# When a routed feed-forward layer fetches its next blocks: rows gathered three blocks ahead instead of five

## The chip, the cores and the metric

One Trainium2 chip, one of its cores. The time is that of one execution on the device, in microseconds (us). The kernel before was timed three times: 1807.56 us median, 1802.42 to 1807.95.

## The reference

Four layers over an activation `x` of 8 x 256 rows of 256 numbers (2048 rows). Each has an attention to a context and a feed-forward part, both with a residual. The feed-forward parts of layer 0 and layer 2 are mixtures of eight experts; they are the ones the change touches. Layer 0 takes the best expert of each row (width 1024), layer 2 the best two (width 512):

```python
x = x + _L0_xattn_ref(...)
x = x + _L0_ffn_ref(_layernorm(x), gate_w, w1, b1, w2, b2)   # 8 experts, best 1, width 1024
x = x + _L1_xattn_ref(...)
x = x + _L1_ffn_ref(...)
x = x + _L2_xattn_ref(...)
x = x + _L2_ffn_ref(_layernorm(x), Wg, bg, W1, b1, W2, b2)   # 8 experts, best 2, width 512
x = x + _L3_xattn_ref(...)
x = x + _L3_ffn_ref(...)

# an expert layer, per row:
#   expert e:  y_e = gelu(x @ w1[e] + b1[e]) @ w2[e] + b2[e]
#   layer 0:   out = p_top * y_top ;  layer 2:  out = sum over the best two of gate_c * y_c
```

## The kernel before, in words

The whole program is one stream per engine, written by hand: each stage (`Setup`, attention 0, `Experts` "e0", and so on to the last feed-forward) appends its instructions to TensorE (PE), VectorE (DVE), ScalarE (ACT), GpSimd (POOL) and SyncE (SP), and named semaphores order them. No scheduler moves anything. `Seat.wait_ge(flag, n)` puts a wait into an engine's stream, and leaves it out where the same engine has already waited for as much.

The class `Experts` (line 837) makes both expert stages. The normalized rows are first stored to a scratch tensor in DRAM (`normed_h`). The rows are then sorted by expert into blocks of 128 rows, of which some are padding: 23 blocks in e0, 39 in e2 (`nt`). A block belongs to one expert. For block i, counting from 0:

- POOL gathers its 128 rows of 256 numbers (128 KB) from `normed_h` with an indirect DMA into `xs[i % 3]` (line 1211). There are three such buffers.
- PE turns it (`turn_pe`, line 982: two transposes into bank 6 or 7). The end of this raises `xt_t`, which is also what frees the buffer for the gather of block i + 3.
- DVE copies the transposed block to SBUF (`turn_dv`, line 1191).
- PE multiplies with the first weights (`up_pe`, line 997: 32 matmuls in e0, 16 in e2), ACT applies the bias and gelu (line 1016), PE multiplies with the second weights (`down_pe`, line 947: 16 and 8 matmuls).
- DVE adds the second bias into `ys[i % 3]` (line 1164) and raises `yc`.
- POOL scatters the 128 result rows to a second scratch tensor (`given_y`, line 1206), again with an indirect DMA.

PE's order in the loop is up(i+1), turn(i+2), down(i), then up(i+2), turn(i+3), down(i+1), and so on (lines 923 to 928). SP streams the expert weights of later blocks all the while (lines 1220 and 1228): two transfers of about 1 MB for each block in e0, two of about 0.5 MB in e2. POOL's stream is gathers and scatters alone, in a fixed order.

Of the kernel before, what the change touches and what calls it, by code (L numbers as in the profile page):

```python
# [240 lines left out]
class Norm:  # L241
# [146 lines left out]
    def po(self, g):  # L388
        for j in range(4):
            self.factor(g, j)  # L390
# [446 lines left out]
class Experts:  # L837
# [355 lines left out]
    def po(self, g):  # L1193
        k, n = self.k, self.n
        self.fence.pass_(g, "po")
        self.norm.po(g)
        g.wait_ge(self.named, 1)
        g.wait_ge(self.stored, 4)
        for i in range(5):
            self.gather(g, i)  # L1200
        g.wait_ge(self.named, 2)
        for i in range(self.nt):
            if i + 5 < self.nt:
                self.gather(g, i + 5)
            g.wait_ge(self.yc, i + 1)
            g.e.indirect_dma_start(out=self.y, out_offset=bass.IndirectOffsetOnAxis(ap=self.place[:, i:i + 1], axis=0),
                                   in_=self.ys[i % 3], in_offset=None).then_inc(self.ay[i % 3].sem, 16)

    def gather(self, g, i):
        g.wait_ge(self.xt_t, i - 2)  # L1210
        g.e.indirect_dma_start(out=self.xs[i % 3], out_offset=None, in_=self.h,
                               in_offset=bass.IndirectOffsetOnAxis(ap=self.source[:, i:i + 1], axis=0)).then_inc(self.ax[i % 3].sem, 16)

# [1443 lines left out]
```

## Time and profile before

| | |
|---|---|
| median of three runs | 1807.56 us |
| the profiled execution's own time | 1807.56 us |
| its span in the profile | 1805.8 us |
| PE busy | 1565.6 us, 87% |
| DVE, ACT, POOL busy | 1058.7, 906.8, 390.6 us |
| mean granted TensorE clock | 0.941 |
| e0's blocks on PE, by start | 287.8 to 456 us |
| e2's blocks on PE, by start | 1480.5 to 1632 us |

The span is the time between the first and last instruction that the profile records; the 1.8 us around it belong to the execution and not to any engine. A timeline row gives start, duration, engine, line, operation, what it writes and reads, how many instructions were merged, and in brackets how long the engine had been idle and what ended that. For POOL the duration of an indirect DMA is that of making its descriptors, not that of the transfer.

### The profile page before, as it was taken

To read this page: it belongs to the slowest core of one execution; us is meant where nothing else is said; L and a number is where in the kernel's file an instruction comes from. 1 tells how busy PE (TensorE), PEld (TensorE's weight loads), DVE (VectorE), ACT (ScalarE), POOL (GpSimd) and SP (SyncE) were. 2 spreads that over 40 slices of the span, in tenths; PEclk is the share of its full clock that TensorE was granted. 3 is DMA by queue.
4 is the path that set the end of the run, shared out by engine and by line. 5 is a ranking of instruction groups with operands and counts; after the bars stand their busy time and mean duration, and the time that the engine had idled before them with its cause. 6 is when DMAs were issued, how large, how long until landed. Compare 5 with 4: busy or idle time off the path is not lost.

```text
span 1805.8 us, 27818 instructions
## 1 busy us (share of the span) xinstructions
PE 1565.6 (87%) x9882; PEld 1188.7 (66%) x9890; DVE 1058.7 (59%) x2954; ACT 906.8 (50%) x2034; POOL 390.6 (22%) x488
## 2 busy tenths in 40 slices
PE   7999965999489999999858699999999689995566
PEld 5777645999357766667535666677766378994444
DVE  7767744111556667666567755555555644225887
ACT  4888831333156666666539455555555102333366
POOL 1000012222232333332240100000000115543734
PEclk9999977999799999999968899999999889997879
DMA  5000047998300000000000200000000149993001
GB/s 167 1 2 1 2 140 291 325 328 280 120 6 7 7 7 7 7 1 1 1 1 1 82 12 7 7 7 7 1 1 1 59 147 309 359 337 104 1 12 36
DMA packets 57496, 143.92 MB, mean 80 GB/s; under 512 B 8208, under 2 KB 35088, under 8 KB 51088
## 3 DMA queue, kind: packets, MB, share of 16 engines
q1 hardware_dynamic: 49296, 123.80, 19.5%
q0 software_dynamic: 5952, 16.26, 2.7%
q10 hardware_dynamic: 2112, 2.10, 0.4%
q8 instruction: 79, 1.29, 0.3%
q14 instruction: 57, 0.47, 0.1%
HBM read 127.72 MB, written 14.42 MB: 79 GB/s over the span
## 4 chain that ended last, share of the span: by engine, by line
PE 70%; DVE 16%; ACT 6%; issue 4%; POOL 3%; DMA 2%; POOLq 1%; SPq 0%; DVEq 0%; ACTq 0%
PE bank L997 8%; PE bank L1425 8%; PE bank L947 8%; PE bank L1479 7%; PE bank L1492 6%; PE bank L1466 5%; PE bank L1429 5%; PE bank L1409 3%; PE bank L669 3%; PE bank L1831 2%; PE bank L685 2%; PE bank L700 2%; ACT p1f L1547 1%; PE bank L2044 1%; PE bank L606 1%
## 5 line engine op out<-in xcount | busy, mean ns | idle before, releaser
L1676 DVE TENSOR_REDUCE small<-bank 128x1 f32<-128x512 f32 x128 | 82.4, 686 | 108.7 <-PE bank L1479 108.7
L1672 DVE CUSTOM_DVE_ANT_0 p1f<-bank,p1f 128x512 f32<-128x512 f32 x128 | 83.2, 687 | 80.9 <-PE bank L1479 80.9
L1550 ACT ACTIVATE p2f<-bank,small 128x512 f32<-128x512 f32 x128 | 86.9, 684 | 86.2 <-DVE small L1676 86.2
L399 POOL TENSOR_SCALAR rs<-mv 128x4 f32<-128x4 f32 x16 | 3.6, 226 | 569.8 <-DVEq L229 554.1
L741 ACT ACTIVATE l<-l,small 128x256 f32<-128x256 f32 x256 | 108.9, 502 | 32.5 <-DVE small L807 32.1
L1547 ACT ACTIVATE p1f<-p1f,small 128x512 f32<-128x512 f32 x128 | 91.2, 714 | 67.5 <-DVE small L1672 67.2
L1016 ACT ACTIVATE e2a<-bank,WB 128x128 f32<-128x128 f32 x156 | 44.6, 369 | 158.8 <-PE bank L997 99.7
L807 DVE CUSTOM_DVE_ANT_0 l<-bank,small 128x256 f32<-128x256 f32 x256 | 90.8, 421 | 13.4 <-PE bank L685 12.5
L1425 PE MATMUL bank<-WA,HT 128*128 128x256 f32 x384 | 94.1, 389 | 4.9 <-DVE p1f L1617 4.9
L1561 ACT ACTIVATE p2f<-bank 128x512 f32<-128x512 f32 x128 | 75.2, 598 | 40.5 <-PE bank L1466 39.0
L1016 ACT ACTIVATE e0a<-bank,WB 128x128 f32<-128x128 f32 x128 | 36.6, 368 | 96.6 <-PE bank L997 96.6
L206 POOL TENSOR_TENSOR small<-small,nhalf 128x8 f32<-128x8 f32 x48 | 80.3, 1672 | 4.0
L1561 ACT ACTIVATE p1f<-bank 128x512 f32<-128x512 f32 x128 | 74.1, 589 | 13.2 <-PE bank L1466 13.2
L1425 PEld LDWEIGHTS bank<-WA,HT 128*128 128x128 f32 x384 | 71.0, 195 | 14.7 <-DVE p1f L1617 5.6
L997 PEld LDWEIGHTS bank<-e2a,WB 128*128 128x128 f32 x624 | 75.6, 192 | 5.6 <-issue 3.7
L997 PE MATMUL bank<-e2a,WB 128*128 128x128 f32 x624 | 76.2, 275 | 2.9 <-DVE e2a L1191 2.9
L1466 PE MATMUL bank<-ident,p1f 128*128 128x128 f32 x512 | 75.0, 275 | 3.4 <-ACT p1f L1561 2.2
L1466 PEld LDWEIGHTS bank<-ident,p2f 128*128 128x128 f32 x512 | 60.8, 141 | 23.6 <-ACT p2f L1561 13.3
L1466 PEld LDWEIGHTS bank<-ident,p1f 128*128 128x128 f32 x512 | 59.8, 141 | 24.5 <-ACT p1f L1561 17.4
L1479 PE MATMUL bank<-p1f 64*128 64x512 f32 x256 | 73.1, 641 | 2.1 <-ACT p1f L1528 2.1
L1466 PE MATMUL bank<-ident,p2f 128*128 128x128 f32 x512 | 74.7, 275 | 0.0
L1479 PE MATMUL bank<-p2f 64*128 64x512 f32 x256 | 73.6, 641 | 1.1 <-ACT p2f L1550 1.1
(414 smaller groups left out, 3822.0 us busy)
## 6 DMA issues: line engine op xcount, KB each, us to landing
WB<-in_L2pack SPq DMA_DIRECT2D x39, 514.0 KB
WB<-in_L2pack SPq DMA_DIRECT2D x39, 512.0 KB
WB<-in_L0pack SPq DMA_DIRECT2D x16, 1028.0 KB
WB<-in_L0pack SPq DMA_DIRECT2D x16, 1024.0 KB
e0a<-in_L0pack SPq DMA_DIRECT2D x7, 1028.0 KB
e0a<-in_L0pack SPq DMA_DIRECT2D x7, 1024.0 KB
e2a<-given_y SPq DMA_DIRECT2D x8, 512.0 KB, 6.5
WB<-in_ctx ACTq DMA_DIRECT2D x4, 512.0 KB
```

Of the source, the lines that this page charges most:

```text
L741: ins = a.e.activation(P[:, h * 256:(h + 1) * 256], P[:, h * 256:(h + 1) * 256], ACT.Exp, scale=-1.0, bias=self.mx[:, m + h:m + h + 1])
L807: ins = v.e.tensor_tensor_reduce(P[:, h * 256:(h + 1) * 256], k.bank(x)[:, h * 256:(h + 1) * 256], self.causal[:, h, :], -1.0, 3.0e38, ALU ...
L947: ins = t.e.matmul(y[:, 0:256], self.gb[i % 2][:, c, :], w[:, self.n1 + c * 256:self.n1 + (c + 1) * 256], start=c == 0, stop=c == nf - 1)
L997: ins = t.e.matmul(bk[:, j * 128:(j + 1) * 128], w[:, c * ff + ft * 128:c * ff + ft * 128 + 128], self.xT[i % 2][:, c, :], start=c == 0, s ...
L1425: ins = t.e.matmul(bk[:, i * 256:(i + 1) * 256], x[:, c, i * 128:(i + 1) * 128], w[:, c, at], start=c == 0, stop=c == 1)
L1429: ins = t.e.matmul(bk[:, i * 256:(i + 1) * 256], w[:, c, hg * 256 + i * 128:hg * 256 + (i + 1) * 128], x[:, c, :], start=c == 0, stop=c == 1)
L1466: ins = t.e.transpose(T[:, j * 128:(j + 1) * 128], self.P[u % 4][:, j * 128:(j + 1) * 128], k.ident[:, :])
L1479: t.e.matmul(k.bank(i % 2), self.Q[g % 2][rows, c, a * 128:(a + 1) * 128], self.K[g % 2][rows, c, :], start=True, stop=True).then_inc(self ...
L1492: ins = t.e.matmul(k.bank(4)[64 * o:64 * o + 64, c * 256:c * 256 + 256], self.V[g % 2][:, j, h * 64:(h + 1) * 64], self.PT[n % 2][o][:, j, ...
L1547: ins = a.e.activation(P, P, ACT.Exp, scale=-1.0, bias=self.mx[:, m:m + 1], accum_out=self.sm[:, m:m + 1])
L1550: ins = a.e.activation(P, k.bank(x), ACT.Exp, bias=self.mx[:, m:m + 1], accum_out=self.sm[:, m:m + 1])
L1561: a.e.activation(self.PT[u // 4 % 2][o][:, :, h * 128:(h + 1) * 128], k.bank(2 + u % 2).rearrange("p (k n) -> p k n", k=4), ACT.Copy).then ...
```

## The change

Five gathers ahead of the loop become three, and in iteration i of the loop POOL issues the gather of block i + 3 instead of block i + 5. The wait of a gather for the turn that frees its buffer was in the helper; it now stands in the loop only. It is the same requirement: the gather of block b waits until block b - 3 is turned.

```diff
         g.wait_ge(self.named, 1)
         g.wait_ge(self.stored, 4)
-        for i in range(5):
+        for i in range(3):
             self.gather(g, i)
         g.wait_ge(self.named, 2)
         for i in range(self.nt):
-            if i + 5 < self.nt:
-                self.gather(g, i + 5)
+            if i + 3 < self.nt:
+                g.wait_ge(self.xt_t, i + 1)
+                self.gather(g, i + 3)
             g.wait_ge(self.yc, i + 1)
             g.e.indirect_dma_start(out=self.y, ...)   # the scatter of block i
 
     def gather(self, g, i):
-        g.wait_ge(self.xt_t, i - 2)
         g.e.indirect_dma_start(out=self.xs[i % 3], ...)
```

What stands in POOL's stream at the start of stage e2, before. `normed_h` is the scratch tensor of normalized rows, `e2a` the stage's SBUF, `given_y` the scratch tensor of results; L1211 is a gather, L1206 a scatter:

```order
245 L399 TENSOR_SCALAR rs<-mv 128x4
246 L400 TENSOR_TENSOR rs<-rs,nhalf 128x4
247 L1211 DMA e2a<-normed_h,e2a 128x256 x6
248 L1206 DMA given_y<-e2a 9088x256
249 L1211 DMA e2a<-normed_h,e2a 128x256
250 L1206 DMA given_y<-e2a 9088x256
```

The same place of the changed kernel, where the scatter has become L1207:

```order
249 L399 TENSOR_SCALAR rs<-mv 128x4
250 L400 TENSOR_TENSOR rs<-rs,nhalf 128x4
251 L1211 DMA e2a<-normed_h,e2a 128x256 x4
252 L1207 DMA given_y<-e2a 9088x256
253 L1211 DMA e2a<-normed_h,e2a 128x256
254 L1207 DMA given_y<-e2a 9088x256
```

Six gathers (blocks 0 to 5) stood ahead of the first scatter, and now four (blocks 0 to 3). After that, one gather and one scatter alternate in both. So the gather that follows the scatter of block j was that of block j + 6 and is now that of block j + 4. Stage e0 shows the same: before,

```order
24 L400 TENSOR_TENSOR rs<-rs,nhalf 128x4
25 L1211 DMA e0a<-normed_h,e0a 128x256 x6
26 L1206 DMA given_y<-e0a 4992x256
27 L1211 DMA e0a<-normed_h,e0a 128x256
28 L1206 DMA given_y<-e0a 4992x256
```

and changed:

```order
24 L400 TENSOR_TENSOR rs<-rs,nhalf 128x4
25 L1211 DMA e0a<-normed_h,e0a 128x256 x4
26 L1207 DMA given_y<-e0a 4992x256
27 L1211 DMA e0a<-normed_h,e0a 128x256
28 L1207 DMA given_y<-e0a 4992x256
```

The streams of PE, DVE, ACT and SP are the same in both kernels.

## Rows read from the trace of the kernel before

**Rows 1.** The page's 40 slices of TensorE and of the DMA engines.
```profile
PE   7999965999489999999858699999999689995566
...
DMA  5000047998300000000000200000000149993001
```
**Rows 2.** Busy time by stretch: window, length, engines, granted clock, DMA share, GB/s.
```profile
300.00:440.00 140.00, 140.00 (x967) 132.00 (x966) 30.79 (x77) 44.83 (x157) 36.29 (x37) 1.00 0.96 337
1480.00:1500.00 20.00, 16.60 (x118) 15.22 (x119) 9.72 (x12) 4.94 (x18) 7.79 (x8) 1.00 0.58 189
1520.00:1600.00 80.00, 80.00 (x556) 75.49 (x555) 25.24 (x49) 25.16 (x88) 46.67 (x44) 1.00 0.97 355
```
**Rows 3.** Chain that ended last, one block of e2: start, length, what.
```profile
1568.47 0.22 PE bank L982 x2
1568.69 1.73 PE bank L947 x8
1570.41 1.78 PE bank L997 x16
```
**Rows 4.** Who waited for the gathers (line 1211): us, times.
```profile
  PE bank L982: 7.2, 1
```
**Rows 5.** Timeline of POOL in e2.
```profile
1571.27 0.99 POOL L1206 DMA_INDIRECT given_y<-e2a  x1 [1.33 <-DVE e2a L1164]
1572.69 0.97 POOL L1211 DMA_INDIRECT e2a<-normed_h,e2a  x1 [0.43 <-issue]
```
**Rows 6.** Timeline of PE at the same place.
```profile
1575.77 0.38 PE L982 MATMUL bank<-ident,e2a 128*128 128x128 f32 x2
```
**Rows 7.** First gathers of e0 on POOL, and PE's first turn.
```profile
282.01 1.23 POOL L1211 DMA_INDIRECT e0a<-normed_h,e0a  x1 [26.45 <-DVE e0a L1130]
283.54 0.97 POOL L1211 DMA_INDIRECT e0a<-normed_h,e0a  x1 [0.30 <-issue]
287.83 0.69 PE L982 MATMUL bank<-ident,e0a 128*128 128x128 f32 x2 [7.21 <-DMA e0a<-normed_h,e0a]
```
**Rows 8.** Software queue's packets: windows 1484.0:1486.3, 1573.5:1575.0, 1575.0:1577.3.
```profile
q0 software_dynamic: 46, 0.13, 18.0%
...
q0 software_dynamic: 1, 0.00, 0.0%
...
q0 software_dynamic: 95, 0.26, 28.9%
```
**Rows 9.** The page's queue list, and POOL's gather at 1484 us.
```profile
q0 software_dynamic: 5952, 16.26, 2.7%
...
1484.03 0.95 POOL L1211 DMA_INDIRECT e2a<-normed_h,e2a  x1 [1.90 <-PE bank L982]
```
**Rows 10.** Line 1211 as a whole: durations in ns, first and last start.
```profile
L1211 POOL DMA_INDIRECT e2a<-normed_h,e2a x39: 947/972/1127, 1446.9 to 1613.7; - x39
```
**Rows 11.** Timeline of POOL and PE in e0.
```profile
334.32 0.99 POOL L1206 DMA_INDIRECT given_y<-e0a  x1 [3.06 <-DVE e0a L1164]
...
344.12 0.38 PE L982 MATMUL bank<-ident,e0a 128*128 128x128 f32 x2
```
**Rows 12.** Chain that ended last, one block of e0.
```profile
344.28 0.22 PE bank L982 x2
344.50 3.46 PE bank L947 x16
347.95 3.57 PE bank L997 x32
```
**Rows 13.** PE's start of e0: the wait for weights, and POOL's fifth gather.
```profile
296.97 3.84 PE L997 MATMUL bank<-e0a,WB 128*128 128x128 f32 x32 [1.74 <-DMA WB<-in_L0pack]
...
295.51 0.94 POOL L1211 DMA_INDIRECT e0a<-normed_h,e0a  x1 [5.77 <-PE bank L982]
```
**Rows 14.** Timeline of PE and POOL at e2's ninth block.
```profile
1512.33 0.38 PE L982 MATMUL bank<-ident,e2a 128*128 128x128 f32 x2
...
1507.83 0.99 POOL L1206 DMA_INDIRECT given_y<-e2a  x1 [1.33 <-DVE e2a L1164]
```

## The prediction

> **What bounds the kernel now.** I read the page first. TensorE is busy in 9 tenths of nearly every slice of both expert stages, at full granted clock, and in the same slices the DMA engines are at 8 to 9 tenths, where they are idle elsewhere [rows 1]. The busy time by stretch makes this exact: in e0 (300 to 440 us) PE is busy 140 of 140 us with the DMA engines at 0.96, in e2 (1520 to 1600 us) 80 of 80 us with the DMA engines at 0.97, both at clock 1.00 [rows 2]. The chain of waits says what ends there: in e2 it is nothing but PE's up (L997, 1.78 us), turn (L982, 0.22 us) and down (L947, 1.73 us), with no gap, 3.73 us a block [rows 3]. Lastly, who waited for the gathers: one wait of 7.2 us in the whole program [rows 4], which is the first block of e0 [rows 7]. So the gathers are hidden entirely behind PE. The question is how much slack they have, and how much is left when each is issued later.
>
> **What the change moves.** It adds no data and no instruction but some waits that have long been met: a gather still needs block b - 3 turned. What moves is the gather's place in POOL's stream. Blocks 0 to 3 are issued as before. From block 4 on, the gather of block j + 4 stands behind the scatter of block j, which waits for the whole of block j to be multiplied and added up. Before, that was the gather of block j + 6. Two block times of lead are given up.
>
> **The lead in e2.** In the steady part, POOL starts a gather at 1572.69 us, after the scatter of 1571.27 [rows 5]. The last gather (block 38) starts at 1613.7 [rows 10], 41.05 us or 11 block times later, so the one at 1572.69 is that of block 27, and by the order it follows the scatter of block 21. Its turn comes 10.5 us later. In the changed kernel the same slot holds block 25, which PE turns at 1575.77 [rows 6]. The slot itself can come a little earlier, since the turn it waited for is no longer asked: scatter start 1571.27 + 0.99 for the scatter + 0.30, the gap between two indirect DMAs with nothing to wait for [rows 7], is 1572.56. The lead is then 1575.77 - 1572.56 = 3.2 us.
>
> **How long a gather takes.** No row times one in e2 directly, since nobody waits. The bounds:
> - Idle DMA engines: the software queue moved 5952 packets for 124 indirect DMAs, 48 each [rows 9]. Of the gather issued at 1484.03 [rows 9], 46 packets start by 1486.3 [rows 8], 2.3 us from the start of its issue. This is a place where the engines had little else to do (share 0.58 in that stretch [rows 2]).
> - Engines at 0.97: between 1573.5 and 1575.0 that queue moves 1 packet, from 1575.0 to 1577.3 it moves 95 [rows 8]. 96 is two DMAs, and the two issued and not yet moved are the scatter of 1571.27 and the gather of 1572.69. So the gather's data starts no earlier than 2.3 us after its issue, and is complete about 4.6 us after it, before whatever the completion adds.
> - The only timed wait: 282.01 to 287.83, 5.8 us, with several large weight transfers starting beside it [rows 7].
>
> So 2.3 us below, 5.8 us above. The changed e2 will run with somewhat less weight traffic per microsecond than now, but the down and up weights still come in bursts, at the same points of each block. I take 4.6 us, from the row nearest in load.
>
> **What that does to the loop.** A gather of 4.6 us does not fit in a lead of 3.2 us. PE then waits at each turn, which holds down(i) behind it, which holds the scatter, which holds a gather. The loop: down(21) ends at 1568.69 + 1.73 = 1570.42 [rows 3]; its scatter starts 1571.27, 0.85 later (DVE's addition lies in this); 0.99 + 0.30 to the gather; L for the gather; then turn 0.22 and down 1.73 of the block pair that it releases. Between the end of down(j) and that of down(j + 2) lie 0.85 + 1.29 + L + 0.22 + 1.73 = 4.09 + L us, against 2 x 3.73 = 7.46 now. It decides from L = 3.37 us on. At L = 4.6 a block takes 8.69 / 2 = 4.35 us, 0.62 more.
>
> **How many blocks.** At the start of e2 vector work makes blocks slower and the DMA engines are less busy, so blocks 4 to 7 nearly fit. Block 8 is the first that clearly doesn't: the scatter of block 4 starts at 1507.83, so its gather could start at 1509.12 and land at 1513.7, where the turn is at 1512.33 [rows 14], 1.4 us late. From block 8 to block 38 are 30 more block times at 0.62 us: 18.6. Sum 1.4 + 18.6 = 20 us. Blocks 5 to 7 may give some tenths, and PE fills its pipeline anew after each wait, some hundredths each; I put both inside the rounding.
>
> **e0.** The same slot: the scatter of block 4 starts at 334.32, its gather could start at 335.61, and block 8 is turned at 344.12 [rows 11]: a lead of 8.5 us, against at most 5.8. Cost 0; PE's 0.22 + 3.46 + 3.57 = 7.25 us a block [rows 12] hides it. If that cover went (L over 8.5), every two blocks would pay the excess.
>
> **What the clock might do.** PE will be busy some 86% of e2's time. In the stretch 1480 to 1500 it was busy 16.6 of 20 us and the granted clock stayed 1.00 [rows 2]. I take nothing for it.
>
> **Sum.** The profiled execution took 1807.56 us (span 1805.8 and 1.8 around it), which is also the median of the three runs. 1807.56 + 20 = 1828 us.
>
> **A rule against it.** The rows give a gather of about 4.6 us under load. The Trainium skill, DMA: Bandwidth & Descriptors, section on the anatomy of one DMA, fits a software-queued DMA by a fixed 2.0 us plus bytes over 436 GB/s; for 128 KB that is an estimate of 2.3 us. By that rule the gather would be in place within the lead of 3.2 us and the change would cost nothing. The idle gather at 1484 us agrees with it about; the loaded one doesn't, as its data is not complete before some 4.6 us.
>
> **Rivals.**
> - No change (not slower). Once the loop stretches, the DMA engines are no longer saturated and the gather falls to L at or under 3.4 us; then it fits in, and e2 costs 0 to 3 us: 1808 to 1811 us. (The skill's rule above would come out here.) For it: the 2.3 us of the gather at 1484, and that a slower loop lowers the load (0.97 x 3.73 / 4.35 = 0.83). Against: in that case the loop would be fast again and the load back at 0.97; it can only settle between.
> - The load doesn't matter to L, and the completion adds to the packets: L = 5.8 as in e0's first block. Then a block takes 9.89 / 2 = 4.95 us, 1.22 more, and 2.6 + 30 x 1.22 = 39 us: 1846 us. For it: rows 7 have a landing, which the packets don't. Against: there three gathers and six large loads were started together.
> - e0 is late too: L of 10 us there makes the loop 0.85 + 1.29 + 10 + 0.22 + 3.46 = 15.8 us for two blocks against 14.5 [rows 12], 0.67 us a block over 19 blocks, 13 us more: 1841 us. Against: nothing in the trace takes 8.5 us.
> - Faster: with fewer gathers out early, the weights come sooner. PE waits 1.74 us for weights at e0's start, until 296.97, while POOL issues the fifth gather at 295.51 [rows 13], which now goes out after the first scatter. Its data can move at the earliest 2.3 us after its issue, when the weights have landed. At most 1.7 us, so 1806 us, and less than can be told.
>
> **Chances.** e2 stalls each block, L between 3.6 and 5.8: 0.80. No visible change: 0.12. e0 as well: 0.04. Faster by whatever: 0.04. A measurement of this kernel can tell about 0.3%, 5.4 us, from no change. The stall case is slower by more than that unless L is under 3.7. So slower 0.85, same 0.11, faster 0.04. The range is 1811 to 1846: below, the point at which the no-change case begins, above, L = 5.8.
>
> **What would show it.** In the changed profile PE's turns of e2 (L982) from about block 8 on should each wait for "DMA e2a<-normed_h", some 0.5 to 0.7 us each, and blocks come every 4.35 us; the DMA share there falls to about 0.83; e0's blocks keep 7.25 us without such waits. If L982 has no such waits, the lead or L is wrong. If the waits come in e0, L grows with the load far more than I allow. If e2's blocks are slower but L982 does not wait for the gather, something else took its place, such as the weights or the result buffers.

## The result, and the profile after

The changed kernel takes 1836.85 us (median of 4 runs, 1834.88 to 1841.38) against 1807.19 us before (4 runs, 1802.42 to 1807.95). The ratio is 1.0173, 95% interval 1.0147 to 1.0199: it is slower by some 30 us. The profiled execution took 1839.67 us, of which 1837.9 are its span, against 1807.56 and 1805.8.

The page of the changed kernel, its slices of TensorE, of the granted clock and of the DMA engines (compare [rows 1]):

```profile
span 1837.9 us, 27818 instructions
PE   7999957999499999999677799999998787885566
PEclk9999988999699999999888899999999899997889
DMA  5000048996300000000000200000001368883001
```

e0 (slices 7 to 10, counted from 1) reads much as before, e2 (slices 33 to 36) doesn't: PE has fallen to 7 to 8 tenths, and the DMA engines, at 9 before, to 8. The busy time by stretch gives e0 from 300 to 440 us, and e2 from 1520 to 1600 us (compare [rows 2]; the last three columns are granted clock, DMA share and GB/s):

```profile
300.00:440.00 140.00, 140.00 (x962) 131.87 (x962) 30.37 (x76) 43.69 (x154) 37.22 (x38) 1.00 0.93 334
...
1520.00:1600.00 80.00, 64.75 (x421) 58.48 (x419) 20.56 (x38) 18.47 (x65) 36.37 (x33) 0.98 0.82 264
```

PE is busy 64.75 of 80 us in e2 where it was busy all 80. The DMA engines are at 0.82, where 0.83 was forecast, and this agreement is luck: the forecast scaled 0.97 by the block times, and with the 4.99 us that a block takes in this stretch (79.8 us from the turn of block 10 to that of block 26) the same scaling gives 0.73. The bytes did fall like that, from 355 to 264 GB/s; the busy share fell less. What PE waits for, over e2 (us in total, times, longest):

```profile
PE bank L982 <- DMA e2a<-normed_h,e2a: 25.3, 19, 2.9
PE bank L997 <- DVE e2a L1191: 2.9, 3, 1.7
```

The first row did not exist before; the second is the same as before. Five more waits of the same turns, 2.6 us together, stand under other names; at each of them the trace lacks some of the gather's landing records. And the chain that ended last, over two of its loops in e2 (compare [rows 3], where it was PE's own instructions without a gap):

```profile
1561.83 0.44 DVE e2a L1164
1562.27 0.27 issue
1562.54 0.99 POOL given_y L1207
1563.52 0.30 issue
1563.83 4.64 DMA e2a<-normed_h,e2a
1568.46 0.04 issue
1568.51 0.44 PE bank L982 x2
1568.95 1.74 PE bank L947 x8
...
1571.53 0.99 POOL given_y L1207
1572.52 0.30 issue
1572.82 5.65 DMA e2a<-normed_h,e2a
1578.47 0.04 issue
1578.52 0.44 PE bank L982 x2
```

This is the loop of the prediction, link by link: addition, scatter, 0.30 us, gather, turn, down, and again the addition. It leads from each block to the next but one (down(j) to down(j + 2)), and more than half of it is the gather in flight.

Which stage lost the time is read from the first and last start of the turns (line 982), in e2 before, then in e2 and e0 after:

```profile
L982 PE MATMUL bank<-ident,e2a x78: 272/273/328, 1480.5 to 1624.4; 128*128 128x128 f32 x78
...
L982 PE MATMUL bank<-ident,e2a x78: 272/273/331, 1476.8 to 1655.9; 128*128 128x128 f32 x78
L982 PE MATMUL bank<-ident,e0a x46: 272/273/474, 286.4 to 444.0; 128*128 128x128 f32 x46
```

e0's turns span 157.6 us, before 157.9 (287.8 to 445.7). e2's span 179.1 us, before 143.9 (1480.5 to 1624.4): 35.2 us more. That e2 begins 3.7 us earlier is no gain of the change: in the experiments, whose code up to that point differs little or not at all, it begins anywhere between 1472 and 1481 us, except in the one that slows e0. I compare stages by this length below, as it is free of that spread. (It has one of its own: the same code of e2 took 179.1 us here and 176.1 us in another kernel below.)

### The profile page after: what moved, and what is told of

It is laid out like the page before. It is cut to its first block, busy times and chain, and to the rows that moved or that the text cites. A ratio compares the mean times of both kernels' runs of the same rounds, so it can differ in the third digit from the quotient of the medians.

```text
span 1837.9 us, 27818 instructions
## 1 busy us (share of the span) xinstructions
PE 1569.6 (85%) x9882; PEld 1188.7 (65%) x9890; DVE 1058.8 (58%) x2954; ACT 905.9 (49%) x2034; POOL 390.2 (21%) x488
## 3 DMA queue, kind: packets, MB, share of 16 engines
q8 instruction: 79, 1.29, 0.3%
## 4 chain that ended last, share of the span: by engine, by line
PE 64%; DVE 16%; ACT 6%; DMA 5%; issue 4%; POOL 3%; POOLq 1%; SPq 0%; DVEq 0%; ACTq 0%
PE bank L1425 8%; PE bank L1479 7%; PE bank L947 6%; PE bank L1492 6%; PE bank L997 5%; PE bank L1466 5%; PE bank L1429 5%; DMA e2a<-normed_h,e2a 4%; PE bank L1409 3%; PE bank L669 3%; PE bank L1831 2%; PE bank L685 2%; PE bank L700 2%; ACT p1f L1547 1%; PE bank L2044 1%
## 5 line engine op out<-in xcount | busy, mean ns | idle before, releaser
L947 PE MATMUL bank<-WB,e2a 128*128 128x256 f32 x312 | 74.6, 383 | 0.0
```

Of the source, the lines that this page charges most:

```text
L947: ins = t.e.matmul(y[:, 0:256], self.gb[i % 2][:, c, :], w[:, self.n1 + c * 256:self.n1 + (c + 1) * 256], start=c == 0, stop=c == nf - 1)
```

## The experiments

My theory (A): a gather in e2 has a lead of 3.2 us and takes about 5, because it is issued only when the block four before it has been added up and its scatter issued. The rivals are named in each expectation.

**One block more of lead.** The gather behind the scatter of block j is that of block j + 5:

```diff
-        for i in range(3):
+        for i in range(4):
+            g.wait_ge(self.xt_t, i - 2)
             self.gather(g, i)
...
-            if i + 3 < self.nt:
-                g.wait_ge(self.xt_t, i + 1)
-                self.gather(g, i + 3)
+            if i + 4 < self.nt:
+                g.wait_ge(self.xt_t, i + 2)
+                self.gather(g, i + 4)
```

> Gathers issued four blocks ahead in both stages: the gather behind the scatter of block j is that of block j + 5. Theory A (the lead): in e2 the lead is one block time more than in the changed kernel, 3.2 + 3.73 = 6.9 us, which is over any gather time seen in e2 under steady load (about 5 us by the changed kernel's waits). PE never waits for a gather after e0's first block: 1807 us, within 4 us. Theory B (the place): gather and scatter are issued back to back at the same point of each block as in the changed kernel and disturb the weight transfers there; the distance matters little: some 1830 us or more.

Measured 1807.51 us (10 runs) against 1806.64 (19 runs of the kernel before on the same chip): ratio 1.0010, interval 0.9994 to 1.0027. e2's turns span 144.2 us (1475.1 to 1619.3). Theory B falls: the scatter and the gather are issued back to back here as well, and it costs nothing. But the lead is not ample. The trace shows one wait for a gather in e2:

```profile
  DMA e0a<-normed_h,e0a: 14.3, 2
  DMA e2a<-normed_h,e2a: 0.2, 1
```

(This view counts the weight loads of a turn too, so that e0's one wait of 7.2 us stands as two.) From block 3 on, a gather of e2 took up to 6.6 us here from the start of its issue to its landing, and the lead is about 6.9 us. (The time to landing is read from the trace's landing records, up to 16 for each gather, to the last one present. In e2 many gathers lack some of the 16, so there these times are lower bounds.)

**One stage at a time.** The distance as a number per stage, 3 and 5 or 5 and 3:

```diff
+        ahead = 3 if self.tag == "e0" else 5
-        for i in range(3):
+        for i in range(ahead):
+            g.wait_ge(self.xt_t, i - 2)
             self.gather(g, i)
...
-            if i + 3 < self.nt:
-                g.wait_ge(self.xt_t, i + 1)
-                self.gather(g, i + 3)
+            if i + ahead < self.nt:
+                g.wait_ge(self.xt_t, i + ahead - 2)
+                self.gather(g, i + ahead)
```

> Three blocks ahead in e0, five in e2 as before. Theory A: the lead in e0 is 8.5 us and a gather takes less, so nothing changes: 1807 us, and no wait of L982 for a gather but the first. Theory C (e0 shares in the loss): 23 of 62 blocks are e0's; if the loss were by block, a third of 30 us, 1817 us.

> Five blocks ahead in e0 as before, three in e2. Theory A: all of the loss: 1837 us, within 4 us. Theory C: some 1827 us.

Late in e0 only: 1806.68 us, ratio 1.0005 (0.9991 to 1.0019). Late in e2 only: 1836.83 us, ratio 1.0181 (1.0159 to 1.0203), e2's turns from 1477.2 to 1653.3, 176.1 us. All of the loss is e2's; theory C falls.

**The gather in front of the scatter.** Same block, same wait for `yc`, the two issues exchanged:

```diff
-        for i in range(3):
+        for i in range(4):
+            g.wait_ge(self.xt_t, i - 2)
             self.gather(g, i)
...
-            if i + 3 < self.nt:
-                g.wait_ge(self.xt_t, i + 1)
-                self.gather(g, i + 3)
             g.wait_ge(self.yc, i + 1)
+            if i + 4 < self.nt:
+                self.gather(g, i + 4)
             g.e.indirect_dma_start(out=self.y, ...)
```

> As the changed kernel, but the gather of block j + 4 stands in front of the scatter of block j instead of behind it, after the same wait for block j. Theory A: the loop loses the scatter's issue, 0.99 + 0.30 us for two blocks. Between the ends of down(j) and down(j + 2) lie 0.85 + L + 1.95 = 2.80 + L; with L = 4.9 a block takes 3.85 us instead of 4.5 or so: 19 us faster than the changed kernel, about 1816 us, 5 to 10 us over the kernel before. Rival D (the transfer and not the chain decides; a gather gets through the loaded DMA engines when there is room, whenever it was issued): 1.3 us earlier in the queue gives nothing, 1837 us.

Measured 1824.62 us, ratio 1.0117 (1.0092 to 1.0141): 12 us faster than the changed kernel, where 19 to 21 were expected. The direction settles that POOL's issue of the scatter is a link of the loop (rival D falls). The size shows that the gather does not stay as long as it was. POOL's timeline:

```profile
1565.27 0.97 POOL L1211 DMA_INDIRECT e2a<-normed_h,e2a  x1 [2.14 <-DVE e2a L1164]
1566.54 0.99 POOL L1207 DMA_INDIRECT given_y<-e2a  x1 [0.31 <-issue]
```

By the trace's landing records the gathers of blocks 8 to 38 took 5.26 us in the mean here, from the start of their issue, against 4.84 in the changed kernel, so part of what the order gains goes back into the flight: (1.29 - 0.42) / 2 x 30 = 13 us. Why they take longer is not shown. The faster loop loads the DMA engines more (share 0.87 against 0.82), but the order alone may do it: in e0, with the same 7.25 us a block and the same share of 0.93 in both kernels, the gathers took 7.02 us in front of the scatter and 6.46 behind it.

**VectorE's wide steps moved.** In both kernels six scatters of e2 take 1.71 to 1.78 us on POOL instead of 0.99. They stand beside the six wide steps in which VectorE prepares weights of the last layer. Changed kernel, POOL and then VectorE:

```profile
1523.96 1.77 POOL L1207 DMA_INDIRECT given_y<-e2a  x1 [2.12 <-DVE e2a L1164]
1526.04 0.97 POOL L1211 DMA_INDIRECT e2a<-normed_h,e2a  x1 [0.30 <-issue]
...
1523.59 1.28 DVE L2328 TENSOR_SCALAR WA<-WA,small 128x2048 f32<-128x2048 f32 x1
```

The edit puts such a step in front of the block's addition:

```diff
+            early = self.tag == "e2" and 8 <= i < 14
+            for other in self.beside if early else ():
+                other.step_dv(v, i)
             x = v.e.value_load(...)
             ...
-            for other in self.beside:
+            for other in () if early else self.beside:
                 other.step_dv(v, i)
```

> The changed kernel with VectorE's six 2048-wide steps of e2 (blocks 8 to 13, 1.2 us each) in front of that block's addition instead of behind it. Six scatters take 1.72 to 1.78 us to issue instead of 0.99, always beside such a step. Theory E (shared access between VectorE's wide step and GpSimd's descriptor writing): with the step moved away the six scatters take 0.99 us and six loops are 0.75 us shorter: 4.5 / 2 = 2 to 3 us faster than the changed kernel, 1834 us. Rival: the six scatters are slow for another reason (their data, the state of the queue): they stay at 1.7 us and the time at 1837 or, by the additions being later, above it.

The six scatters take 0.99 us, as theory E says. But two of the steps now meet a gather, and these are slow in their place:

```profile
1522.39 0.99 POOL L1210 DMA_INDIRECT given_y<-e2a  x1 [2.34 <-DVE e2a L1167]
1523.68 1.88 POOL L1214 DMA_INDIRECT e2a<-normed_h,e2a  x1 [0.30 <-issue]
...
1524.16 1.28 DVE L2331 TENSOR_SCALAR WA<-WA,small 128x2048 f32<-128x2048 f32 x1
```

So the slowness follows the step and not the scatter. The kernel with the gather in front shows it too: there the six gathers, issued beside the same steps, take 1.70 to 1.77 us, and no scatter does. The time is 1835.53 us (5 runs, 1830.01 to 1840.46), ratio 1.0162 (1.0141 to 1.0182), which can't be told from the changed kernel's, and e2's turns span 173.9 us against 179.1 and 176.1 in the two kernels with the changed kernel's e2: whether the six are worth 2 us is not shown.

**e2 without reloading weights.** Only the first four blocks' weights are loaded; the changed kernel and the kernel before, each with this edit:

```diff
-        self.a1 = [k.dma(f"ew{i}", len(range(i, nt, nwb))) ...]
+        self.a1 = [k.dma(f"ew{i}", 1 if tag == "e2" else len(range(i, nt, nwb))) ...]
         (self.a2 likewise)
-            t.wait_ge(self.a1[i % self.nwb], i // self.nwb + 1)
+            t.wait_ge(self.a1[i % self.nwb], 1 if self.tag == "e2" else i // self.nwb + 1)
         (self.a2 likewise)
-        for i in range(self.nt):                               # SP's reloads
+        for i in range(0 if self.tag == "e2" else self.nt):
```

> The changed kernel, whose e2 loads expert weights for its first four blocks only and uses these four again for the rest, so the weights of 35 blocks are left out and the result is not the reference's. Theory A with a gather that grows under load: the DMA engines are nearly idle in e2, a gather takes about 2.7 us from issue start, the loop is 4.09 + 2.7 = 6.8 us for two blocks and no longer decides: a block takes 3.73 us, 1804 to 1809 us. Rival F (the gather's time is of its own, descriptors and many small reads, and not of the load): waits stay, 1830 us or more.

> The kernel before with the same weights left out in e2. Nothing in e2 waits for weights there, so all theories expect the time of the kernel before, 1807 us, within 4 us. It is the base for the run without reloads.

The kernel before with it: 1805.29 us (one run). The changed kernel: 1810.93 us (6 runs), ratio to the kernel before 1.0027 (1.0011 to 1.0043). Of 30 us some 5 remain. The stretch 1520 to 1600 us of the latter:

```profile
1520.00:1600.00 80.00, 79.03 (x540) 73.39 (x540) 24.45 (x48) 24.02 (x84) 45.43 (x42) 1.00 0.22 69
```

Same stream on POOL, same distance, same lead: with the DMA engines at 0.22 in place of 0.82 PE is busy again. By the landing records the gathers took 3.01 us in the mean and up to 3.9, and the loop, which decides from 7.46 - 4.36 = 3.10 us on (its constant of 4.36 us is taken up below), is at its threshold, not under it: rival F falls, and my 1804 to 1809 was a little too good.

**Half of the reloads.** In e2 only the first weights (`up`) are still reloaded; the second (`down`) are loaded for the first four blocks and used again:

```diff
         (self.a2, its count and its wait, as in the edit above; self.a1 stays)
-            if 0 < i and i - 1 + self.nwb < self.nt:
+            if self.tag == "e0" and 0 < i and i - 1 + self.nwb < self.nt:
                 self.load_down(s, i - 1 + self.nwb)
```

> The changed kernel, but in e2 the second weights (down) are loaded for the first four blocks only and used again, while the first weights (up) are loaded for every block. The second weights of 35 blocks are left out, so the result is not the reference's. Half of the weight traffic of e2 remains. Theory A with a gather that grows with load step by step: L about 3.7 us, between 2.8 (no reloads) and 4.8 (all); the loop is 4.36 + 3.7 = 8.1 us for two blocks, 4.03 a block, about 10 us over the kernel before: 1815 us. Rival G (the gather is only slow when the engines are saturated): as without reloads, 1809 to 1811 us. Rival H (any weight transfer beside it costs the gather its full 2 us, since they start at the same point of the block): 1830 us or more.

1814.22 us (4 runs), ratio 1.0051 (1.0031 to 1.0072); PE's waits in e2 and the stretch:

```profile
PE bank L982 <- DMA e2a<-normed_h,e2a: 4.1, 9, 0.8
...
1520.00:1600.00 80.00, 76.91 (x527) 71.27 (x526) 23.25 (x46) 22.81 (x80) 44.13 (x41) 1.00 0.64 198
```

The loss goes with the load: by the DMA share in e2, 0.22, 0.64 and 0.82 give some 5, 8 and 30 us over the kernel before. Rival H falls. Rival G can't be told from theory A by the time (the intervals of 1811 and 1814 touch). The gathers themselves took 3.23 us in the mean here, close to the 3.01 without reloads and below the 3.7 that a growth step by step asked for. Most of the loss arises between 0.64 and 0.82. Whether that is the load as such or where in the block the second weights come, no run separates.

**e0 one block later still.** In e0 the gather of block j + 3 goes behind the scatter of block j; e2 stays as before the change:

```diff
-        for i in range(3):
+        for i in range(3 if self.tag == "e0" else 5):
+            g.wait_ge(self.xt_t, i - 2)
             self.gather(g, i)
...
-            if i + 3 < self.nt:
-                g.wait_ge(self.xt_t, i + 1)
-                self.gather(g, i + 3)
+            if self.tag == "e2" and i + 5 < self.nt:
+                g.wait_ge(self.xt_t, i + 3)
+                self.gather(g, i + 5)
...
             g.e.indirect_dma_start(out=self.y, ...)            # scatter of block i
+            if self.tag == "e0" and i + 3 < self.nt:
+                self.gather(g, i + 3)
```

> e2 as before (five ahead). In e0 the gather of block j + 3 stands behind the scatter of block j, one block later still than in the changed kernel. Theory A: the lead in e0 is 8.5 - 7.25 = 1.3 us against a gather of about 6.3 us. Now the chain from the end of down(j) runs through scatter and gather to turn(j + 3) and down(j + 1), a single block: 0.85 + 1.29 + L + 0.22 + 3.46 = 5.82 + L. With L between 5.5 and 6.3, 11.3 to 12.1 us a block against 7.25, over 20 blocks 81 to 97 us: 1888 to 1904 us. With the lighter load L may fall to 4 (9.8 us a block, 51 us, 1858 us). Theory C (a waiting gather costs about 1 us a block, as in e2): 1830 us.

1915.48 us (one run), 110 us over the kernel before, beyond the 81 to 97 expected. The chain over one loop:

```profile
388.69 0.69 PE bank L982 x2
389.38 6.07 PE bank L947 x16
...
395.58 0.44 DVE e0a L1164
396.01 0.27 issue
396.28 0.99 POOL given_y L1208
397.27 0.30 issue
397.57 4.61 DMA e0a<-normed_h,e0a
402.19 0.04 issue
402.23 0.69 PE bank L982 x2
```

13.54 us for one block. Two terms of the expectation were wrong, in opposite directions. The gather takes 4.6 us, not 5.5 to 6.3: the DMA engines are at 0.56 here, the lighter load that the expectation named. With 4.6 its own sum gives 10.4 us a block and 64 us in all. But down takes 6.07 us where it took 3.46 [rows 12], and the stretch 320 to 460 shows why:

```profile
320.00:460.00 140.00, 104.93 (x525) 91.29 (x525) 14.75 (x43) 24.20 (x85) 19.89 (x21) 0.78 0.56 185
...
530.00:550.00 20.00, 14.24 (x97) 13.06 (x95) 2.06 (x6) 4.56 (x16) 3.92 (x4) 1.00 0.53 178
```

The granted clock is 0.78 in the mean, a mixture of the two levels, 1.2 and 2.4 GHz. PE waits some 3 us before each turn, and the down shown runs mostly at the low one. The second row is e0's end, where the clock is 1.00 though PE waits 3 us before each turn as well: there a block takes 10.4 to 10.5 us, as the sum has it. The structure of the loop held, also in another stage and at another length; the clock, some 3 us a block, was missing from the sum.

**The biases after block 1's weights**, an attempt to improve the kernel before:

```diff
-            if i == 0:
+            if i == 1:
                 s.e.dma_start(self.yb..., self.b2d...)
```

> The kernel before, with one transfer moved in both expert stages: the 1 MB of second biases (HT<-in_L0b, HT<-in_L2b) is issued after the weights of block 1 instead of after those of block 0. In e0 PE waits 1.7 us for the first weights of block 1; 1 MB less ahead of them makes them land some 3 us sooner, so this wait goes; the first weights of block 2 are as late as now and may take 0.8 us back. 1 to 1.7 us faster, which 5 rounds may not tell from nothing: 1805.5 us against 1807. Rival: the first additions of block 0 wait for the biases: some us slower.

1804.99 us (12 runs), ratio 0.9995 (0.9983 to 1.0007): no difference that can be told. What was meant did happen. PE's second up of e0 no longer waits for weights (compare [rows 13]):

```profile
293.67 3.81 PE L997 MATMUL bank<-e0a,WB 128*128 128x128 f32 x32 [0.61 <-DVE e0a L1191]
```

No version here beats the kernel before by more than the measurement can tell.

## Why the prediction was right, and where its sum was short

**What bounds the kernel, and what moves.** Right. With four blocks ahead e2's turns take 144 us again, PE's own time.

**The lead in e2.** No run measures the 3.2 us directly, as PE's waits stretch it, but they bear it out: gathers of 3.01 us in the mean nearly fit, those of 4.84 don't, and one block time more (6.9 us) suffices, barely. (The distance to the last gather is 41.0 us and not 41.05; it is 11 block times either way.)

**The sign.** The turns of e2 wait for the gather and e0's don't (but for the first, as before), as forecast, but not each of them and not evenly: 19 waits of 1.3 us in the mean and up to 2.9, where each turn was to wait 0.5 to 0.7. A block takes 4.76 us in the mean from block 8 on, where 4.35 was forecast.

**The loop.** Right in its links; mis-sized in two. After a wait, the turn takes 0.44 us until down begins, not 0.22, and 0.04 us lie between landing and turn. I had taken the duration of a turn in a PE that never stops. The constant is 4.36 us and not 4.09.

**The gather.** I took 4.6 us. The two gathers of the chain above took 4.64 and 5.65 us; the trace's landing records, read over all of blocks 8 to 38, give 4.84 in the mean, from 3.2 to 6.1. Only 9 of these 31 gathers have all 16 records, so 4.84 is a lower bound. My value was read from its packets only, and what completion adds was named and then not added.

**The sum of e2.** The turns of blocks 8 to 38 took 142.9 us, before 112.0: 31.0 more, where 18.6 stood in the prediction. The missing 12.4, worked out term by term:
- the constant of the loop: 0.27 / 2 x 30 = 4.0 us;
- the gather: (4.84 - 4.6) / 2 x 30 = 3.6 us;
- the six slow scatters, 6 x 0.75 / 2 = 2.2 us. They could be seen in the kernel before, hidden behind PE; I took 0.99 for all. This term is worked out, not shown by a time;
- the clock, in one place. The longest wait, 2.90 us, is followed by a down of 2.91 us instead of 1.89 and a slow up, together at most 1.7 us:

```profile
1558.51 0.44 PE L982 MATMUL bank<-ident,e2a 128*128 128x128 f32 x2 [2.90 <-DMA e2a<-normed_h,e2a]
1558.78 2.91 PE L947 MATMUL bank<-WB,e2a 128*128 128x256 f32 x8
1561.48 2.64 PE L997 MATMUL bank<-e2a,WB 128*128 128x128 f32 x16
...
1558.00:1566.00 8.00, 7.49 (x37) 6.76 (x38) 1.28 (x3) 1.14 (x4) 1.96 (x2) 0.79 0.66 227
```

These are up to 11.5 of 12.4 us; none of the four was measured by a run of its own. Up to block 8 the stage lost 4.1 us, where I had 1.4. Block 8's turn waited 2.13 us, and block 5's, which the prediction put inside the rounding with blocks 6 and 7, waited 1.62:

```profile
1497.52 0.44 PE L982 MATMUL bank<-ident,e2a 128*128 128x128 f32 x2 [1.62 <-DMA e2a<-normed_h,e2a]
```

Together 35.1 us of e2 in this one execution. The two medians are 29.7 us apart, against the 20 of the prediction; the two profiled executions are 32.1 apart, since this one began e2 earlier.

**e0.** The cost is 0, as forecast, but the bound was wrong. I wrote "at most 5.8 us"; issued behind the scatter, e0's gathers took 6.46 us in the mean and up to 7.3 by the landing records, against 4.80 in the kernel before at about the same load (0.93 and 0.96). Of the lead of 8.5 us only 1.2 were left at the tightest place, where the prediction counted on 2.7. POOL and PE at one block of the stage, the gather of 341.16 for the turn of 349.68:

```profile
341.16 0.97 POOL L1211 DMA_INDIRECT e0a<-normed_h,e0a  x1 [0.30 <-issue]
...
349.68 0.38 PE L982 MATMUL bank<-ident,e0a 128*128 128x128 f32 x2
```

**The clock.** I took nothing for it, which was right but for that one place. That there was only one is not explained by the waits' length. Another wait in e2, of 2.76 us, left the clock at its upper level:

```profile
1615.85 0.44 PE L982 MATMUL bank<-ident,e2a 128*128 128x128 f32 x2 [2.76 <-DMA e2a<-normed_h,e2a]
1616.12 1.89 PE L947 MATMUL bank<-WB,e2a 128*128 128x256 f32 x8
```

In the kernel that is late in e2 only, a wait of 1.93 us was followed by a down of 2.79 us, and one of 2.77 us by a down of 1.89.

**The rivals.** "No change" required the gather to fall to 3.4 us once the loop stretches. It fell, from at least 5.42 us in the mean in the kernel before to 4.84, and the loop settled between, as the argument against it said. The Trainium skill's fixed cost plus bytes over bandwidth (DMA: Bandwidth & Descriptors, anatomy of one DMA), by which an estimate of 2.3 us came out, is near to what the run without reloads shows (3.01 us in the mean, at a DMA share of 0.22) and is half of what a gather takes beside the weights; at 0.82 the measurement decides. The Trainium skill (DMA: Bandwidth & Descriptors, Latency and other measured facts) gives the memory's access latency as 0.2 us on average and 2 us at high load. The growth from 3.01 to 4.84 us between a share of 0.22 and 0.82 is in line with that, though no run here separates memory from queue. The rival with L = 5.8 gave 1846 us and erred on the other side by 9 us.

## What to carry to other kernels

A prefetch that the profile shows as free is free by its lead: write down, for each, from which event it may start, when it is needed, and how long it takes under the load of that very stretch. If a change shortens the lead below that, don't price it as one wait but as a loop: add every link from the event back to itself, with the first instruction after a wait at its slow duration, and divide by the number of blocks that one turn of the loop advances. And a distance that a longer stage tolerates (7.25 us a block) can cost a shorter one (3.73 us) everything, under one line of code.

## What the runs showed of the hardware that I had not expected

- An indirect gather of 128 KB took from the start of its issue to its landing 2.6 to 3.9 us with the DMA engines at 0.22, and 3.2 to 6.1 us at 0.82. In e0, at 0.93 to 0.96, it took 4.80 us in the mean when issued 2.2 us after the scatter had been issued, 6.46 us right behind a scatter and 7.02 us right in front of one. So it isn't that the scatter stands ahead of it in the queue; whether its nearness or the place relative to the weights' bursts does this stays open.
- While VectorE ran a 128x2048 `tensor_scalar` of 1.2 us, GpSimd's issue of an indirect DMA took 1.63 to 1.88 us instead of 0.97 to 0.99, gather or scatter.
- How long TensorE waited did not by itself decide its granted clock. In e2 of the changed kernel it stayed at the upper level, 2.4 GHz, after waits of up to 2.13 us and one of 2.76 us, and went to the lower, 1.2 GHz, after the one of 2.90 us; in the kernel late in e2 only it went to the lower after a wait of 1.93 us. In e0 one block later still it was at 0.78 in the mean with 3 us of waiting in each block, and at 1.00 in the last 20 us of the stage with the same waits.
